# Run-tile counts, queue orders of ScalarE, SyncE and GpSimd, and the last eight shared subtractions on GpSimd instead of VectorE

### What does this kernel compute?

```
x = x + tanh(g_xattn[0]) * attn_L0(layernorm(x), ctx, ctx)      # causal, 16 heads of 16
x = x + tanh(g_ffn[0])   * ffn_L0(layernorm(x))                 # top 2 of 16 experts, hidden 128, plus a shared MLP, hidden 256
x = x + tanh(g_xattn[1]) * attn_L1(layernorm(x), ctx, ctx, mask)
x = x + tanh(g_ffn[1])   * ffn_L1(layernorm(x))                 # top 2 of 8 experts, hidden 1024, relu
```

### What was edited?

Ten edits stand in one diff. (1) `RUN_TILES` of 47 and 39 replaces 48 and 40 as the number of expert tiles that run; tables and DRAM areas keep their size. (2) SyncE issues the loads of context and x for tile t+2 ahead of `load_stage(t, 1)`. (3) ScalarE does both `split_hi` of step t after the exponentials. (4) The tag is copied by ScalarE behind `high_rows`, not by GpSimd. (5) GpSimd does the second `split_lo` of tile 15 in step 15 and not at the start of step 16. (6) `fade` stands later in ScalarE's step. (7) In layer 1 the low rows of tiles 13 to 15 are VectorE's, after `slot_ok`. (8) In step 17 VectorE does the shared pair 4, 5 ahead of `choose`. (9) After `slot_ok` of layer 1 TensorE runs 40 matmuls on zeros, 512 columns each. (10) The low halves of the shared tiles 8 to 15 are subtracted by GpSimd, between and behind its last three scatters of layer 0. The copy of a constant into `blank` also moves from the start of GpSimd's program to the gap between the layers.

```diff
+RUN_TILES = (47, 39)
+LATE = 13
                 def attend(t, L=L):                      # SyncE
+                    if not isinstance(t.v, int) or t.v + 2 < T:
+                        load_ctx(L, t.plus(2))
+                        if L == 0:
+                            need(sp, x_in[t.par], 16 * (t.half + 1))
+                            load_x(t.plus(2))
                     load_stage(L, t, 1)
...
-                    if not isinstance(t.v, int) or t.v + 2 < T:
-                        if L == 0:
-                            need(sp, x_in[t.par], 16 * (t.half + 1))
-                            load_x(t.plus(2))
-                        load_ctx(L, t.plus(2))
...
+            def shared_low(t):                           # GpSimd
+                pool.wait_ge(sh_hi, t.v + 1)
+                pool.tensor_tensor(sh_hlo[t.par], sh_hid[t.par], sh_hhi[t.par], ALU.subtract).then_inc(sh_lo, 1)
...
-                    pool.wait_ge(fade_ok, t.half + 1)
-                    pool.tensor_copy(xs_tagged[t.par][:, D:D + TAG], tags[:, t.v, :]).then_inc(tag_ok, 1)
                     pool.wait_ge(tag_ok, t.v + 1)
...
-                    if inside(t, -1):
+                    if inside(t, -1) and t.v < T:
                         split_lo(L, t.plus(-1), 1)
...
                     if t.v == T - 1:
                         power(1, t.plus(T * L - 1))
+                        split_lo(L, t, 1)
...
-                        if i:
+                        if i and not (L and k.v >= LATE):
                             low_rows(L, k)
                         scatter(L, k)
+                        if L == 0 and t.v == T + 2:
+                            for q in LEFT[i] + (LEFT[i + 1] if i == 2 else []):
+                                shared_low(q)
...
                 act.activation(xs[t.par][:, 0:D], xr, ACT.Copy).then_inc(xshi_ok, 1)
+                if L:
+                    act.wait_ge(fade_ok, t.half + 1)
+                    act.activation(xs_tagged[t.par][:, D:D + TAG], tags[:, t.v, :], ACT.Copy).then_inc(tag_ok, 1)
...
                         values(L, t)
-                        split_hi(L, t, 0)
...
                         max_copy(L, t)
+                        exps(L, t)
+                        split_hi(L, t, 0)
                         split_hi(L, t, 1)
-                        exps(L, t)
...
                 for q in pair:                           # VectorE, shared
-                    shared_low(q)
+                    if q.v < LEFT[0][0].v:
+                        shared_low(q)
...
                         logits(L, t.plus(-2))
-                        last(14, 0, 1)
                         if L == 0:
                             shared(pair_of(4))
+                        last(14, 0, 1)
...
+                if L:
+                    for k in range(LATE, T):
+                        dve.wait_ge(xshi_ok, T + k + 1)
+                        dve.tensor_tensor(xs[k % 2][:, D:2 * D], xr, xs[k % 2][:, 0:D], ALU.subtract).then_inc(xs_ok, 1)
...
                 pe.wait_ge(slot_ok, L + 1)
+                if L:
+                    idle(20)
```

More of the change, by code:

```diff
@@ L611, in store_y @@
                 s = ex[0]
[L612 removed]
+                n = min(2, RUN_TILES[0] - 2 * J.v) if isinstance(J.v, int) else 2
+                need(pool, s["y"], 2 * J.v + n)
                 dst = y.rearrange("(j i p) d -> j p i d", i=2, p=P)[bass.ds(J.v, 1)].rearrange("a p i d -> (a p) i d")
@@ L626, in _ @@
                 if L:
+                    pool.wait_ge(cf_in, 16)
+                    pool.tensor_copy(blank[:, 2 * D:2 * D + 2].bitcast(F32), ids[:, T:T + 1]).then_inc(blank_ok, 1)
                     for o in range(2):
@@ L650, in attend @@
                     for k in rows[:1]:
-                        low_rows(L, k)
+                        if not (L and k.v >= LATE):
+                            low_rows(L, k)
                     if L and inside(t, 3):
@@ L675, in _ @@
                 pool.wait_ge(o, 16 * T // 2)
-            for j in range(SLOT_TILES[1]):
+            for j in range(RUN_TILES[1]):
                 add_rows(j)
-            for o in added:
-                pool.wait_ge(o, 16 * SLOT_TILES[1] // 4)
+            for i, o in enumerate(added):
+                pool.wait_ge(o, 16 * len(range(i, RUN_TILES[1], 4)))
             gate.close()
@@ L805, in attend @@
                         xnT_copy(1, L, t.plus(-2))
+                    if L and t.v >= 7 and (t.v % 2 or t.v >= T):
+                        fade({T: 10, T + 1: 12, T + 2: 14}.get(t.v, t.v - 7))
                     last = len(rows) if t.v < T or L else 1
@@ L851, in expert0 @@
                     act.activation(sig0[q], bank[2 + q][:, P:2 * P], ACT.Silu).then_inc(s["sig"], 1)
-                    if not isinstance(j.v, int) or j.v + 2 < SLOT_TILES[0]:
+                    if not isinstance(j.v, int) or j.v + 2 < RUN_TILES[0]:
                         turn(j.plus(2))
@@ L860, in expert1 @@
                 def expert1(j, s=s, experts=experts, number=number):
-                    if not isinstance(j.v, int) or j.v + 2 < SLOT_TILES[1]:
+                    if not isinstance(j.v, int) or j.v + 2 < RUN_TILES[1]:
                         turn(j.plus(2))
@@ L880, in _ @@
                 turn(Tile(0, 1, 4))
-                tiles(act, SLOT_TILES[L], 4, 4, expert1 if L else expert0, gate, unroll=4)
+                tiles(act, RUN_TILES[L], 4, 3, expert1 if L else expert0, gate, unroll=4)
             gate.close()
@@ L1323, in expert1 @@
                         result(j.plus(-2))
-                    if j.off % 2 == 0 and (more or j.v + 2 < SLOT_TILES[1]):
+                    if j.off % 2 == 0 and (more or j.v + 2 < RUN_TILES[1]):
                         weigh(j.plus(2))
@@ L1337, in _ @@
                     weigh(Tile(0, 0, 4))
-                tiles(dve, SLOT_TILES[L], 4, 4, expert1 if L else expert0, gate, unroll=4)
+                tiles(dve, RUN_TILES[L], 4, 3, expert1 if L else expert0, gate, unroll=4)
                 for i in (2, 1):
-                    result(Tile(0, SLOT_TILES[L] - i, 4))
+                    result(Tile(0, RUN_TILES[L] - i, 4))
             gate.close()
@@ L1762, in _ @@
                 turn_rows(Tile(0, 1, 4))
-                tiles(pe, SLOT_TILES[L], 4, 4, expert1 if L else expert0, gate, unroll=4)
+                tiles(pe, RUN_TILES[L], 4, 3, expert1 if L else expert0, gate, unroll=4)
                 for i in (2, 1):
-                    j = Tile(0, SLOT_TILES[L] - i, 4)
+                    j = Tile(0, RUN_TILES[L] - i, 4)
                     hidden_ready(j)
```

8 lines of the change are left out of this document (2 added, 6 removed).

### Where does the old version spend its time?

How to read it: one execution, slowest core, us unless ns; L and a number is a source line. 1 busy time by engine, 2 the same in 40 slices (tenths; PEclk the granted TensorE clock), 3 DMA queues, 4 the chain that set the end, 5 groups by cost and what they waited for, 6 DMA issues and landing times. The chain is left out here.

```text
span 870.5 us, 28843 instructions
## 1 busy us (share of the span) xinstructions
PE 713.4 (82%) x10420; PEld 612.7 (70%) x10433; DVE 593.8 (68%) x1689; ACT 387.6 (45%) x914; POOL 355.1 (41%) x378
## 2 busy tenths in 40 slices
PE   7989888988678998677787887762199999999992
PEld 4778667877567886466666665652099999999991
DVE  4667978888786667457789878876256666666661
ACT  2444454454446674154443444542244444444440
POOL 1232354454560223255555676766512222223222
PEclk8998999899899999999979799996599999999997
DMA  5242222222342664224433434431423323333221
GB/s 160 68 139 66 75 66 84 75 84 66 110 157 82 192 187 152 75 85 135 135 100 110 138 115 138 133 123 56 153 63 51 49 49 49 49 49 49 36 26 18
DMA packets 53402, 81.47 MB, mean 94 GB/s; under 512 B 7744, under 2 KB 42816, under 8 KB 53056
## 3 DMA queue, kind: packets, MB, share of 16 engines
q1 hardware_dynamic: 40448, 55.50, 21.5%
q0 software_dynamic: 12288, 24.19, 11.4%
q10 hardware_dynamic: 576, 0.53, 0.2%
HBM read 51.79 MB, written 28.41 MB: 92 GB/s over the span
## 5 line engine op out<-in xcount | busy, mean ns | idle before, releaser
L1658 PE MATMUL bank<-work,arena 128*128 128x128 bf16 x2496 | 198.7, 220 | 0.0
L1683 PE MATMUL bank<-arena,work 128*128 x1104 | 178.3, 273 | 1.9 <-DVE work L1327 1.2
L1658 PEld LDWEIGHTS bank<-work,arena 128*128 x2496 | 167.2, 99 | 6.1
L622 POOL DMA_INDIRECT out_x<-work,x x40 | 63.7, 1594 | 174.0 <-DVE work L1273 157.6
L571 POOL TENSOR_TENSOR rstd<-vareps,mhalf 128x1 f32<-128x1 f32 x64 | 38.9, 607 | 195.8 <-DVE vareps L903 195.7
L922 DVE TENSOR_REDUCE bank<-bank 128x4 f32<-128x512 f32 x128 | 82.9, 694 | 46.4 <-PE bank L1409 21.7
L767 ACT ACTIVATE arena<-work 128x384 bf16<-128x384 f32 (+1 forms) x64 | 50.8, 794 | 114.4 <-DMA work<-in_slab 114.2
L578 POOL TENSOR_TENSOR arena<-work,arena 128x384 bf16<-128x384 f32 (+1 forms) x64 | 97.9, 1538 | 0.7
L1683 PEld LDWEIGHTS bank<-arena,work 128*128 128x128 bf16 x1104 | 92.6, 98 | 7.7 <-issue 2.7
L870 ACT ACTIVATE work<-bank,b 128x128 f32<-128x128 f32 x160 | 45.7, 369 | 111.2 <-PE bank L1658 111.2
L607 POOL DMA_INDIRECT xg<-work,slot_pair x64 | 64.1, 1002 | 34.0 <-DVE slot_pair L1032 16.2
(11 more groups left out here) (170 smaller groups left out, 1450.0 us busy)
## 6 DMA issues: line engine op xcount, KB each, us to landing
work<-in_slab SPq DMA_DIRECT2D x32, 512.0 KB, 4.8
work<-in_slab SPq DMA_DIRECT2D x32, 192.0 KB, 2.7
work<-xg SPq DMA_DIRECT2D x48, 128.0 KB, 2.1
y<-work POOLq DMA_DIRECT2D x24, 256.0 KB, 2.6
work<-xg SPq DMA_DIRECT2D x40, 130.0 KB, 2.2
work<-in_ctxT SPq DMA_DIRECT2D x32, 128.0 KB, 3.7
xg<-blank SPq DMA_DIRECT2D x32, 128.0 KB, 2.0
x<-in_x SPq DMA_DIRECT2D x16, 128.0 KB, 2.8
```

The lines of the kernel that those rows point to most:

```text
L622: pool.indirect_dma_start(out, bass.IndirectOffsetOnAxis(ap=whom[:, j:j + 1], axis=0), yrow[j % 4 // 2][:, j % 2, :], None, compute_op=ALU ...
L1658: i = pe.matmul(to, column(w, c, e, most, P), v, start=(k == 0 and q == 0), stop=(k == KT - 1 and q == 2))
L1683: i = pe.matmul(bank[6 + j.par][:, 0:D], a, column(w, c, e, most, D), start=(k == 0 and q == 0), stop=(k == nk - 1 and q == 2))
```

### What were the times without the change?

| what | us |
|---|---|
| three timed runs | 868.56, 874.32, 869.89 |
| their median | 869.89 |
| the profiled execution | 872.23 |
| its span, first to last instruction | 870.5 |

### Did it help?

Change in run time: -5.4%.

Four runs of the changed kernel gave 821.23 to 826.89 us, median 824.53; the kernel before, beside them, 871.67. The ratio is 0.9458 with an interval of 0.9402 to 0.9513. Six further runs in another set gave a median of 823.57 against 869.49 (0.9492, 0.9443 to 0.954). The profiled execution took 826.79, its span is 825.1 instead of 870.5: 45.4 us shorter, where 49.4 were forecast.

A forecast was written before the change was run, and what follows sets the result against it. No engine is full in the attention loops; a step is a ring of waits. Gains 26 + 12 + 3 + 0 + 0.4 + 5.5 + 1.7 + 0.8 = 49.4 us; span 870.5 to 821.1, median 821, range 808 to 845.

The forecast's parts named there:

- Layer 1's loop: Layer 1's attention steps: less waiting and fewer held VectorE operations, 14.3 to some 12.4 us a step; 26 us, bounds 12 and 36.
- the ring of load, rounding and subtraction: Cover for edit 3 in layer 1's loop: these take 11.2 us in a row, under the 12.4 us step by 1.2.
- The held operations: Layer 1's loop: VectorE operations on lines 1007 and 1028, held while GpSimd subtracts, 13.2 us of VectorE's busy time.
- rival A: GpSimd becomes layer 1's bound, held operations may only move; layer 1 gains 12, total 835 us; chance 0.14.
- Layer 0's loop: Layer 0's attention steps: waits for x go, exponentials no longer behind the slab; 12 us, bounds 9 and 16.
- Layer 0's tail: Behind layer 0's loop: the first shared product loses its 3.28 us wait for ScalarE's silu; 3 us, bounds 0 and 3.3.
- The term of 0 for edit 10: Layer 0's tail: eight shared subtractions move from VectorE to GpSimd; net 0, bounds -4 and +3 us.
- Rival C: Layer 0's tail: GpSimd's eight subtractions hold VectorE 5.6 us, last scatters 4 us beyond their cover; 831 us; chance 0.08.
- One tile less: Expert stages: 0.4 us in layer 0 (bounds 0 and 1.4), 5.5 us in layer 1 (bounds 4.5 and 7).
- Layer 1's tail and the zeros: Behind layer 1's loop: tail gains 1.7 us (bounds -1 and 3.5), matmuls on zeros 0.8 (bounds -1 and 1.8).
- B: Slab waits only move to the next step's head; layer 1 gains nothing, layer 0 10; 849 us; chance 0.07.
- D: Halves end up in series: a layer 1 step takes 18.7 us, 62 us lost there, total 909; chance 0.04.

The follow-up runs named there:

- the last run: Changed kernel with edit 7 undone and, in layer 1, tile 15's second subtraction moved behind the last scatter: median 818.87 us, ratio to the kernel before 0.9394.

### Why was the prediction right, and where it was not?

The time fell in the range and near the value, and the two loops gave 39 us where 38 were forecast. Some of this closeness is luck: layer 0's loop and the additions gave 5.1 us more than forecast, all other stretches together 9.2 less. The steps one by one:

- **Layer 1's loop.** The size was nearly right (22.3 us for 14 steps against 26), its assignment was not. The prediction took the gain from edit 3, by ScalarE's slab wait, and weighed as its cover only the ring of load, rounding and subtraction. Of the loads that stand behind a half-slab in SyncE's list it weighed x in layer 0, but not the context in layer 1. Edit 3 by itself is worth 9.3 us: the context was late next, and edit 2, worth 0.3 us alone, moves it ahead. The step is 12.7 us, just over the 12.2 to 12.6 that were to show it right.
- **The held operations** moved to other lines in part, as rival A feared: of the 13.2 us at lines 1007 and 1028, 1019 and 1040 keep 7.6 (16 x 0.149 and 8 x 0.648, against the same 176 ns), and 4.8 came new at line 987. The prediction's 13.2 us also left out line 1010, held before as well (463 ns) and freed in part (333). GpSimd did not become the bound: it waits 48.3 us for VectorE's moments in the loop.
- **Layer 0's loop** was undersized: 15.8 instead of 12. Edit 2 alone gave 14.3, more than all x waits together (11.4). The trace of that run shows two things beside them: VectorE's wait for scores fell by 2.5 us (20.9 to 18.4), and TensorE, granted 0.94 of its clock on average in these steps before and 0.98 with edit 2, was busy 156.5 us instead of 163.3. The clock does go with time here: of the profiles of one and the same program for these steps, two at 1.00 throughout took 164.96 and 164.97 us, one at 0.99 took 166.57, and six at 0.98 took 166.86 to 167.26. How much each gave is not shown. The prediction had no term for the clock in the loops.
- **Layer 0's tail.** The 3.28 us before the first shared product went; the product comes 17.39 instead of 20.24 us behind the last row maxima, but the stretch is only 1.6 shorter. The term of 0 for edit 10 may have been too low by 3 us or more, at the edge of its bound of +3, but its own share is open. Rival C did not come: the cover of the last scatters held.
- **One tile less.** 6.8 us between the additions against 5.5, inside the bounds. In four profiles with 40 tiles the additions take 214.0 to 215.5 us, in the ten with 39 208.3 to 208.8, so that 5.2 to 7.2 us is what one tile is worth. Of the 0.4 in layer 0 nothing shows, but so little could not show there.
- **Layer 1's tail and the zeros** failed: 1.6 us lost where 2.5 were to be gained. The prediction moved the subtraction out of the way of the power and did not ask what VectorE does meanwhile, though the earlier trace rows shows just that; it gave edit 7 half a loss, and the low rows behind the table took all the gain; and it set the zeros' length against the arrival of rows in one direction only. They cost if they end after the rows (about 1 us in the last run), but also if they end well before them (0.9 us): the first tile ran at a granted clock of 0.50, not the 1.0 that was to show the prediction right.

Rivals B and D are excluded for the changed kernel: slab waits did not move but fell by two thirds, and no step of layer 1 took longer than 16.3 us, where D had 18.7 for each.

### What carries over to other kernels?

When a wait stands in front of useful work in an engine's order and is moved behind it, look in the list of the engine that ends that wait, and see what is queued there behind it: that is late next, and the gain may need a second move. A subtraction on GpSimd costs not only GpSimd's own time; set it where VectorE waits or runs operations that it does not hold, such as the row maxima here. Filler that is to keep the clock up must reach to the work it is meant for.

### What did the runs show of the hardware?

- Forty matmuls of 512 columns brought the granted clock from 0.50 to 1.00, and a standstill of 2.96 us before the work itself was followed by 6.8 us at 0.50. It cost 2.4 to 3.1 us from the first tile to the first addition: 18.14 against 15.74 (zeros up to the rows) and 15.00 (rows sooner).
- GpSimd is held too, not only VectorE: two subtractions of 256 columns took 2.01 us instead of 1.30 where VectorE worked on its table.
- VectorE's row maxima, whose input and output are both in `bank` (PSUM), were not held: all 128 of the changed kernel took 685 to 700 ns, and 39 of them ran for more than half of their time beside one of GpSimd's half-slab subtractions. The operation of 0.17 us took 2.15 beside one.
- The same program does not start alike: in two profiles of the changed kernel the first row maxima came 21.55 and 18.31 us after the start, and the times of the runs carry this. Stretches of a trace, cut at events that all kernels have, tell smaller differences, but not everywhere: in the five profiles with 40 zeros and edit 7, layer 1's stretch from the first expert tile to the first addition took 18.05 to 18.14 us, while the stretch behind layer 0's first expert tile varied from 94.58 to 97.78 us with 47 tiles.
